# A written-out prologue for the first two rounds of a chunked state-space and feed-forward kernel

**Trace summary.** How to read it: one execution, slowest core, us unless ns; L and a number is a source line. 1 busy time by engine, 2 the same in 40 slices (tenths; PEclk the granted TensorE clock), 3 DMA queues, 4 the chain that set the end, 5 groups by cost and what they waited for, 6 DMA issues and landing times.

```text
span 2240.8 us, 32115 instructions
## 1 busy us (share of the span) xinstructions
PE 2104.5 (94%) x10112; PEld 940.7 (42%) x10112; DVE 1787.0 (80%) x2784; ACT 1616.3 (72%) x3217; POOL 1233.1 (55%) x975
## 2 busy tenths in 40 slices
PE   5789999999999999999999999999999999997976
PEld 2234444444444444444444444444444444443432
DVE  6567787887878888797888878788787888876777
ACT  2556777778777777877778777777877777777666
POOL 0244637466473756646476563746647375664746
PEclk8899999999999999999999999999999999998989
DMA  5320001001010000101000000100101000000000
GB/s 160 107 91 1 29 11 35 23 20 38 1 48 11 29 29 19 38 1 48 10 29 29 19 29 10 36 22 20 38 1 48 10 29 29 20 20 1 38 12 26
DMA packets 14824, 68.14 MB, mean 30 GB/s; under 512 B 1936, under 2 KB 2576, under 8 KB 9408
## 3 DMA queue, kind: packets, MB, share of 16 engines
q1 hardware_dynamic: 14656, 66.10, 8.4%
HBM read 49.32 MB, written 16.78 MB: 29 GB/s over the span
## 4 chain that ended last, share of the span: by engine, by line
PE 74%; issue 9%; DVE 8%; ACT 6%; POOL 1%; DMA 1%; DVEq 0%; ACTq 0%; POOLq 0%; SPq 0%
PE work L1097 9%; PE work L1000 8%; PE work L1001 8%; PE work L1002 8%; PE work L1098 8%; PE work L1085 8%; PE work L1086 7%; PE acc L1002 4%; PE acc L1000 4%; PE acc L1001 4%; DVE ffn_tmp L777 3%; PE work L1119 1%; DVE zT L797 1%; PE work L1131 1%; PE acc L1033 1%
## 5 line engine op out<-in xcount | busy, mean ns | idle before, releaser
L777 DVE SCALAR_TENSOR_TENSOR ffn_tmp<-work,par,ffn_tmp 128x512 f32<-128x512 f32 x768 | 572.2, 745 | 148.2 <-PE work L1086 121.3
L938 POOL TENSOR_TENSOR zT<-zT,tmp 128x512 f32<-128x512 f32 x416 | 542.3, 1315 | 172.3 <-ACT tmp L513 167.9
L931 POOL TENSOR_TENSOR f_ring<-ffn_tmp,f_ring 128x512 f16<-128x512 f32 x256 | 317.5, 1240 | 470.0 <-ACT f_ring L498 470.0
L797 DVE SCALAR_TENSOR_TENSOR zT<-work,par,zT 128x512 f32<-128x512 f32 x544 | 404.5, 744 | 183.3 <-PE work L1098 183.1
L513 ACT ACTIVATE tmp<-work,par 128x512 f32<-128x512 f32 x416 | 284.0, 683 | 252.8 <-PE work L1098 251.6
L1000 PE MATMUL work<-xT_ring,win 128*128 128x512 f16 x1024 | 391.9, 383 | 39.6 <-DVE xT_ring L691 19.3
L1097 PE MATMUL work<-f_ring,q 128*128 128x512 f16 x1024 | 390.1, 381 | 30.3 <-DVE ffn_tmp L777 15.6
L1085 PE MATMUL work<-nT,q 128*128 128x512 f16 x1024 | 390.7, 382 | 15.3 <-ACT zT L506 8.3
L1001 PE MATMUL work<-xT_ring,win 128*128 128x512 f16 x1024 | 391.4, 382 | 0.0
L1002 PE MATMUL work<-xT_ring,win 128*128 128x512 f16 x1024 | 390.9, 382 | 0.0
L1086 PE MATMUL work<-nT,q 128*128 128x512 f16 x1024 | 390.0, 381 | 0.0
(11 more groups left out here) (87 smaller groups left out, 2847.7 us busy)
## 6 DMA issues: line engine op xcount, KB each, us to landing
conv_acc<-xT_dram SPq DMA_DIRECT2D x32, 512.0 KB, 3.7
xr<-x_dram SPq DMA_DIRECT2D x16, 1024.0 KB, 4.9
out_dram<-x1b SPq DMA_DIRECT2D x15, 1024.0 KB, 3.8
x1b<-q_dram SPq DMA_DIRECT2D x4, 1024.0 KB, 4.7
ffn_tmp<-q_dram SPq DMA_DIRECT2D x4, 1024.0 KB, 4.8
x1b<-win_dram SPq DMA_DIRECT2D x2, 1024.0 KB, 8.3
ffn_tmp<-win_dram SPq DMA_DIRECT2D x2, 1024.0 KB, 7.2
x1b<-wout_dram SPq DMA_DIRECT2D x1, 1024.0 KB, 4.9
```

Source lines behind the costliest of these rows:

```text
L777: nc.vector.scalar_tensor_tensor(fa[:, s % 2, :], bank(c, "fc1", (s, g))[:, :], col(COL_S1 + KD * s + g), fa[:, s % 2, :], ALU.mult, ALU.a ...
L797: nc.vector.scalar_tensor_tensor(zT[:, m, :], src[:, :], scale, zT[:, m, :], ALU.mult, ALU.add).then_inc(s_zd, 1)
L931: nc.gpsimd.tensor_tensor(f_ring[:, s % 3, 1, :], fs[:, s % 2, :], f_ring[:, s % 3, 0, :], ALU.subtract).then_inc(s_flo, 1)
L938: nc.gpsimd.tensor_tensor(zT[:, m, :], zT[:, m, :], tmp[:, m - 2, :], ALU.add).then_inc(s_zp, 1)
```

**Starting point.**

| what | value |
| --- | --- |
| time, median of 3 runs (lowest, highest) | 2245.12 us (2242.89, 2245.33) |
| the profiled execution: its own time, span | 2242.57 us, 2240.8 us |
| PE (TensorE) busy over the span | 2104.5 us, 94% |
| DVE (VectorE), ACT (ScalarE), POOL (GpSimd) busy | 80%, 72%, 55% |
| PE busy, 0 to 20, 20 to 40, 40 to 60, 60 to 80 us | 6.96, 16.27, 9.41, 16.98 us |
| PE busy, 80 to 100, 100 to 120, 120 to 140, 140 to 160 us | 10.80, 18.07, 14.86, 19.20 us |
| granted clock in these eight stretches | 1.00, 1.00, 0.53, 0.78, 0.83, 1.00, 0.91, 1.00 |
| one eviction of an x projection by ACT (L443), mean, 0 to 175 us | 680 ns |
| PE busy, 300 to 420 us | 117.52 us of 120 |

**Computes.**

```python
# x: (8, 1024, 512); E = 1024, D_STATE = 16, F = 2048
x_proj, z = split(x @ W_in + b_in, 2)                 # (8, 1024, 1024) each
x_conv = causal_depthwise_conv(x_proj, conv_w, taps=4) + conv_b
def step(h, xt):                                      # 1024 steps, one after the other
    h = tanh(xt @ A + h)
    return h, h @ C.T + Dp * xt
_, s4 = scan(step, 0, x_conv)
x = layernorm(x + (sigmoid(z) * s4) @ W_out + b_out)
# feed-forward part, its int weights scaled by group of 128 rows
h = layernorm(x) * gamma + beta
h = silu(h @ dequant(fc1_q) + fc1_bias) @ dequant(fc2_q) + fc2_bias
x = layernorm(x + x + 0.5 * h)                        # x is the first layernorm's result
```

**Modification.** Rounds 0 and 1 no longer run through the common body; each engine gets its own list for them, and the common body starts with round 2. The inputs of chunks 0 and 1 are loaded whole into two buffers that are idle then (`xr` and `zT`). All eight z projections of chunk 0 go to the four accumulator banks, their tanh values into eight buffers (four in `nT`, four in `zT`). ScalarE makes the high part of three of the six float pieces. The scan of chunk 0 stands on ScalarE beside the x projection of chunk 1, and most of the scan of chunk 1 beside the output projection of chunk 0. GpSimd converts all eight integer pieces and adds the bias to the residual before its first gate. The three parts that only rounds 0 and 1 used (other step numbers, `R.first`, `R.second`) are gone from the body, and helpers take their bank as an argument.

```diff
-        ct_raw = zT[0:3 * NS, 0:2, :].rearrange("p a b -> p (a b)")
+        ct_raw = f_ring[0:3 * NS, 0:2, :, :].rearrange("p a b c -> p (a b c)").bitcast(F32)
+        x_first = [xr, zT]
+        th_nT = nT[:, :, :, :].rearrange("p a b c -> p (a b c)").bitcast(F32)
+        th_first = [th_nT[:, e * TOK:(e + 1) * TOK] if e < KD else zT[:, e - KD, :] for e in range(KE)]
...
-            for r in range(CHUNKS + 3):
+            for r in range(2, CHUNKS + 3):
...
+        HI_ACT = (2, 3, 4)
...
+        def piece_parts(n):
+            kind, k = PIECES[n]
+            raw = stage[n % 2].rearrange("p (a b) -> p a b", a=4)
+            if kind == "wout":
+                hi, lo = (wout[:, q, 4 * k:4 * k + 4, :] for q in range(2))
+            else:
+                at = (0 if kind == "win_x" else E) + k * E // 2
+                hi, lo = (win[:, q, :, at:at + E // 2] for q in range(2))
+            return hi, lo, raw
...
+            def load_first(c):
+                for half in range(2):
+                    k = slice(2 * half, 2 * half + 2)
+                    sp.dma_start(x_first[c][:, k, :], xT_d[c][:, k, :]).then_inc(s_xfirst[c], 16)
             sp.dma_start(par[:, :], par_d).then_inc(s_par, 16)
-            load_xT(0, 0)
+            load_first(0)
             load_piece(0)
-            load_xT(0, 1)
             load_piece(1)
+            load_first(1)
             for dst, src in ((a_sb[:, :, :], a_d), (selu[:, :], selu_d), (selh[:, :, :, :], selh_d),
                              (ct_raw, ct_d), (ident[:, :], ident_d), (bout[:, :], bout_d)):
                 sp.dma_start(dst, src).then_inc(s_const, 16)
             sp.dma_start(b2_sc[:, :], b2_d[0:1, :].rearrange("o (k p) -> p (o k)", p=P),
                          allow_slow_non_contiguous=True).then_inc(s_const, 16)
+            for n in range(2, 4):
+                load_piece(n)
+            sp.wait_ge(s_xlo, 4)
+            sp.dma_start(xr[:, :, :], x_d[0]).then_inc(s_xres_in, 16)
+            for n in range(4, len(PIECES)):
+                load_piece(n)
+            load_xT(2, 0)
+            load_xT(2, 1)
...
+            def x_hi_first(c, k):
+                act.wait_ge(s_xfirst[c], 32)
+                nc.scalar.activation(xT_ring[:, c, 0, k, :], x_first[c][:, k, :], ACT.Copy).then_inc(s_xhi, 1)
+            def piece_hi(n):
+                act.wait_ge(s_stage[n % 2], 16 * (n // 2 + 1))
+                hi, lo, raw = piece_parts(n)
+                nc.scalar.activation(hi, raw, ACT.Copy, scale=W_SCALE).then_inc(s_wact_hi, 1)
...
+            def gate_tanh_first(e):
+                act.wait_ge(s_z_ps, e + 1)
+                if e == 0:
+                    act.wait_ge(s_setup, 4)
+                nc.scalar.activation(th_first[e], acc_bank[e % 4][:, :], ACT.Tanh,
+                                     bias=bz_half[:, e:e + 1], scale=0.5 / W_SCALE).then_inc(s_th, 1)
+            def gate_plus_one_first(e):
+                act.wait_ge(s_th, e + 1)
+                nc.scalar.activation(th_first[e], th_first[e], ACT.Copy, bias=1.0).then_inc(s_th1, 1)
...
             nc.scalar.preload_act_table_set("silu_and_others")
-            for k in range(KD):
-                x_hi(0, 0, k)
-            act.wait_ge(s_par, 16)
-            act.wait_ge(s_setup, 4)
+            def first_rounds():
+                for k in range(KD):
+                    x_hi_first(0, k)
+                act.wait_ge(s_par, 16)
+                act.wait_ge(s_setup, 4)
+                for e in range(KE):
+                    xp_evac(0, e, work[e % 4])
+                    if e == 1:
+                        piece_hi(2)
+                    if e == 4:
+                        piece_hi(3)
+                    if e == 6:
+                        piece_hi(4)
+                    if e in (2, 3):
+                        for k in (2 * e - 4, 2 * e - 3):
+                            x_hi_first(1, k)
+                    if e == 5:
+                        xc_copy(0, 0)
+                        xc_copy(0, 1)
+                for e in range(3):
+                    gate_tanh_first(e)
+                    for q in (2 * e + 2, 2 * e + 3):
+                        xc_copy(0, q)
+                    gate_plus_one_first(e)
+                u_part_evac(0, work[0])
+                carry(0)
+                gate_tanh_first(3)
+                gate_plus_one_first(3)
+                u_evac(0, work[1])
+                for e in range(KE):
+                    for t in range(8 * e, 8 * e + 8):
+                        h_step(0, t)
+                    xp_evac(1, e, work[(e + 2) % 4])
+                gate_tanh_first(4)
+                gate_tanh_first(5)
+                h3_evac(0)
+                gate_tanh_first(6)
+                gate_tanh_first(7)
+                u_part_evac(1, work[2])
+                carry(1)
+                y_hi(0, 0)
+                u_evac(1, work[2])
+                counts = (6, 6, 6, 8, 8, 8, CHAIN_B - 42)
+                for n in range(7):
+                    for t in range(sum(counts[:n]), sum(counts[:n + 1])):
+                        h_step(1, t)
+                    if n < 3:
+                        y_hi(0, n + 1)
+                        xc_copy(1, n)
+                    if n == 3:
+                        xc_copy(1, 3)
+                        x_hi(2, 0, 0)
+                        x_hi(2, 0, 1)
+                    if n == 4:
+                        xc_copy(1, 4)
+                    if n == 5:
+                        xc_copy(1, 5)
+                        x_hi(2, 0, 2)
+                        x_hi(2, 0, 3)
+                xc_copy(1, 6)
+                xc_copy(1, 7)
+                act.wait_ge(s_const, 16 * 7)
+            first_rounds()
             rounds(body)
...
+                if n in HI_ACT:
+                    dve.wait_ge(s_wact_hi, HI_ACT.index(n) + 1)
                 else:
-                    at = 0 if kind == "win_x" else E
-                    at += k * E // 2
-                    hi, lo = (win[:, q, :, at:at + E // 2] for q in range(2))
-                    raw = stage[n % 2].rearrange("p (a b) -> p a b", a=KD)
-                nc.vector.tensor_scalar(hi, raw, W_SCALE, None, ALU.mult).then_inc(s_wconv_hi, 1)
-                dve.wait_ge(s_wconv_hi, n + 1)
+                    nc.vector.tensor_scalar(hi, raw, W_SCALE, None, ALU.mult).then_inc(s_wconv_hi, 1)
+                    dve.wait_ge(s_wconv_hi, n + 1 - sum(q < n for q in HI_ACT))
                 nc.vector.scalar_tensor_tensor(lo, raw, W_SCALE, hi, ALU.mult, ALU.subtract)\
                     .then_inc(s_wconv, 1)
...
+                        if c == 1:
+                            dve.wait_ge(s_U_ps, nth(c - 1, 1, 1))
...
+            def x_lo_first(c, k):
+                dve.wait_ge(s_xhi, nth(c, 4, k + 1))
+                nc.vector.tensor_tensor(xT_ring[:, c, 1, k, :], x_first[c][:, k, :], xT_ring[:, c, 0, k, :],
                                         ALU.subtract).then_inc(s_xlo, 1)
...
-            setup()
-            for n in range(2):
-                for k in (2 * n, 2 * n + 1):
-                    x_lo(0, 0, k)
-                split_piece(n)
+            def conv_pair(c, pair):
+                for j in range(KC):
+                    for i in range(2):
+                        conv_step(c, pair, j, i)
+            def first_rounds():
+                setup()
+                for k in range(KD):
+                    x_lo_first(0, k)
+                split_piece(0)
+                split_piece(1)
+                conv_pair(0, 0)
+                split_piece(2)
+                for pair in range(1, 4):
+                    conv_pair(0, pair)
+                for k in range(KD):
+                    x_lo_first(1, k)
+                split_piece(3)
+                keep_tail(0, 0)
+                keep_tail(0, 1)
+                split_piece(4)
+                setup_ct()
+                for pair in range(4):
+                    conv_pair(1, pair)
+                    if pair == 0:
+                        split_piece(5)
+                    if pair == 2:
+                        h_parts(0)
+                for e in range(KE):
+                    gate_v(0, e, work[e % 2])
+                    if e >= GATE_POOL:
+                        gate(0, e, th_first[e])
+                        y_hi(0, e)
+                    if e == 4:
+                        x_lo(2, 0, 0)
+                        x_lo(2, 0, 1)
+                keep_tail(1, 0)
+                x_lo(2, 0, 2)
+                x_lo(2, 0, 3)
+            first_rounds()
             rounds(body)
...
+            for n in range(N_FLOAT, len(PIECES)):
+                ffn_weights(n)
+            for t in range(TT):
+                x_bias(0, t)
+            gate(0, 0, th_first[0])
+            for e in range(1, GATE_POOL):
+                gate(0, e, th_first[e])
+                y_lo(0, e - 1)
+            for e in range(GATE_POOL - 1, KE):
+                y_lo(0, e)
             rounds(body)
...
```

(103 more changed lines are left out.)

109 lines of the change are left out of this document (46 added, 63 removed).

**Estimate beforehand.** TensorE bounds the kernel from round 2 on, so the gain is round 2's earlier start: a chain through scan, GpSimd's gate and output steps puts it at about 135 instead of 157 us, 22 us earlier: 2223 us, between 2208 and 2237.

**After the run.** Faster: a run takes 0.5% less time than it did.

| what | before | changed |
| --- | --- | --- |
| time, median of 6 runs each | 2244.92 us (2241.84 to 2247.03) | 2232.61 us (2231.0 to 2238.07) |
| ratio of the times | | 0.995, 95% interval 0.9937 to 0.9963 |
| profiled execution, span | 2240.8 us | 2229.2 us |
| first matmul of chunk 0 | 13.04 us | 13.51 us |
| first output step of chunk 0 | 108.44 us | 101.50 us |

The kernel became faster by about 12 us. Round 2 starts 11.3 us earlier in the trace and the span is 11.6 us shorter, so nearly all of the gain arises in the first two rounds and none is given back later. The times in the last four rows are each read from one profiled execution.

A forecast was written before the change was run, and what follows sets the result against it.

The forecast's parts named there:

- The step that this rests on: Rounds 0 and 1: 11.1 us of input waits vanish, z projections fill gaps, a chain through VectorE, ScalarE and GpSimd remains.
- The start of the third round before the change: Start of round 2 in the old kernel, put at about 157 us from chunk 2's second input half landing at 154.3 us.
- The term that was mis-sized: the output steps: Chunk 0's output projection: eight steps at 2.6 to 3 us each, plus about 4 us for a fallen clock, ending near 133 us.
- The wait in front of the first gate: GpSimd before chunk 0's first gate: eight conversions of 2.1 us and four bias adds of 1.38 us, free at about 104 us.
- the estimate of VectorE's work ahead of it: VectorE before chunk 0's scan: about 36 us for splits and first convolution from about 14.5 us, so scan starts near 58 us.
- the price of a convolution: Convolution on VectorE: about 26 us a chunk, at 0.86 us for a tap.
- the forecast 91 us: VectorE, chunk 1: the second convolution ends at about 91 us.
- The strongest way to the other side: GpSimd's conversions and chunk 2's late input pile up with the second scan, clock stays cold: round 2 at 157 us, 2245 us.
- The late input: Chunk 2's input: requested near 109 us after the second scan's input is selected, converted between scan steps near 134 us.

**Why the direction was right and the gain half of what was forecast.**

The kernel was forecast to be 22 us faster (2223 us, between 2208 and 2237) and became 12.3 us faster (2244.9 to 2232.6 us). The main cause of the shortfall is a loop between the engines in the eight output steps of chunk 0: with TensorE's order changed there and nothing else, the kernel took 2215.4 us, 17 us less.

**Why it is faster at all.** From the third round on the kernel is bound by TensorE (busy for 117.5 of 120 us from 300 to 420 us before, 116.4 after) and was not touched, so the change is worth what it moves the start of that round: 153.7 us before, 142.4 us after, 11.3 of the 11.6 us between the spans. Two parts of the change carry that, each shown by undoing it alone. With the input of chunk 1 loaded only after chunk 0's scan input was selected, as before the change, the kernel took 2241.1 us, 8.5 us more (10.4 us by the profiled spans). With the eight z projections of chunk 0 behind the scan instead of in TensorE's gaps it took 2240.1 us, 7.5 us more. The two sum to more than the gain of 12.3 us, so they overlap, or other parts of the change cost a few us; that was not resolved. TensorE's idle time between its first matmul and the third round went from 33.6 us to 26.2 us, and its busy time there from 107.0 to 102.7 us, since less of the same work ran at the low clock (granted 1.00 instead of 0.53 from 40 to 60 us). With a start 0.5 us later these two make the 11.3 us.

**The step that this rests on was right.** The forecast said that the waits for the two halves of an input (11.1 us) go away and that z projections fill gaps, and that what is left is a chain through VectorE, ScalarE and GpSimd to the first gate. That chain is in the trace, with the bias adds of GpSimd as the last thing ahead of the first gate.

**The start of the third round before the change was read 3.3 us too late.** The forecast took it from the landing of the second half of chunk 2's input (154.3 us) and said about 157 us. TensorE began the round on the first half at 153.7 us and lost only 0.65 us waiting for the second. So 3.3 of the 22 us were never there to be won.

**The term that was mis-sized: the output steps.** The forecast gave the eight output steps 2.6 to 3 us each and 4 us for a low clock, 25 to 28 us in all. They took 40.9 us, from 101.5 to 142.4. Counted from the first gate, the forecast had 31 us to the third round (104 to 135) and the trace has 44.7 (97.7 to 142.4): 13.7 us too few behind the gate and 6.3 too many ahead of it make 7.4 us, and with the 3.3 us above they are the 10.7 us by which 22 differs from 11.3. The forecast treated the output steps as a pipeline limited by its slowest engine. But the prologue put the product with C for tile k+2 behind output step k on TensorE, and the low part of tile k+1 behind the gate of tile k+2 on GpSimd. So step k+1 waited for step k, a product, one VectorE and two GpSimd operations, and its turns cost more idle stretches (10.3 us in five waits), and the first three steps ran for the most part at the low clock (0.43 us a matmul instead of 0.22). With each product issued one output step earlier and the selection of the next scan input ahead of them all, and nothing else changed, the eight steps took 24.8 us and the kernel 2215.4 us: 17 us less by the medians, 15.5 us by the spans. That is more than the shortfall of 9.7 us. The loop does not need GpSimd's conversions: with these taken out and the order kept, the eight steps still took 39.1 us.

**The wait in front of the first gate was named, but its cause was half understood.** The forecast had the first gate wait for eight conversions and four bias adds on GpSimd until about 104 us; it came at 97.7 us. The scan of chunk 0 started at 50.05 us, not near 58 us, since the estimate of VectorE's work ahead of it was 8 us too long: the first convolution ended at 42.2 us, not at 50.5. Most of this is the price of a convolution, forecast as 26 us a chunk from a mean of 0.86 us for one step. Undisturbed it takes 4.9 us a pair of tiles, about 20 us: the steps overlap a little, a quarter of them (those with one input) are shorter, and in the kernel before the mean held four steps beside GpSimd's conversions that took 7.24 us instead of 2.73. In its place came a cost that the forecast had not counted there: while GpSimd converts, VectorE's convolution steps go at half their speed, 10.0 us a pair of tiles instead of 5.0. The second convolution ended at 89.3 us, near the forecast 91 us, by luck: two errors cancel. With the conversions and their loads taken out (the feed-forward weights, then other ones, were copied by DMA, and the bias adds ran at 50 us) the kernel took 2214.2 us, 18.4 us less by the medians and 16.6 us by the spans, and the first output step came 14.5 us earlier: 9.3 us of it because that convolution ended earlier, 5.2 us because the gate followed it sooner. Moving the bias adds alone to a time when GpSimd was idle gave about 2 us, hardly clear of the noise, and not their 4.9 us: they ran beside VectorE's convolution there and stretched 3.75 us of it to 7.7 us.

The Trainium skill, SBUF — State Buffer, in the section "SBUF: two separate sides", says that VectorE and GpSimd arbitrate for one pair of ports as an "exclusive lock", not a split of the bandwidth, and names as VectorE's side of it instructions in a two-port mode, or with two SBUF inputs against a GpSimd instruction that reads SBUF. The trace agrees for the steps with two inputs, which took 4.42 us for four instead of 2.73 beside a conversion of about 2 us. The single-input step was stretched as well, 2.58 us for two instead of 1.00; that it runs in a two-port mode would fit, but no row shows the mode.

**The strongest way to the other side** was that GpSimd's conversions, the late input of chunk 2 and a cold clock through the output steps take back everything (2245 us). Conversions and clock did cost much: without the conversions the kernel took 16.6 us less by the spans, and the clock granted from 80 to 140 us was 0.76 to 0.86. The late input did not bind: its second half was converted while output steps were still running, and TensorE went from the last of these into the third round without a wait.

Not settled: how the 17 us of TensorE's order divide between the products with C and the earlier selection, and what the changed order and the missing conversions give together. Neither was run. The selection may well be needed for part of it: with both moved, the input of chunk 2 was requested 12.6 us earlier and converted only 2.8 us before the third round used it.

**What to carry to other kernels.**

When a prologue is written out by hand, follow one item around all engines' lists: if the work for item k+2 stands behind the consumer of item k on one engine, and the last stage of k+1 behind the first stage of k+2 on another, the pipeline has become a loop, and its price is the sum of the stages and not the slowest of them (here turns of 10.3 and 8.1 us, where the output step itself needs 2.6 us at full clock). The sign in the profile is a stretch in which no engine is near full (busy from 100 to 120 us: TensorE 11.2, VectorE 1.5, ScalarE 8.7, GpSimd 6.3 us of 20). And before work is moved onto GpSimd because it is idle there, look at what VectorE does at that time. Last, a mean over a long stretch hides such a slowdown: take the time of one instruction from rows in which nothing disturbs it, and the disturbed ones apart.

**What the runs showed of the hardware that was not expected.**

- GpSimd's conversions (1.9 to 2.2 us each) doubled VectorE's convolution time beside them, 10.0 us against 5.0 us for eight instructions, with DMA at 286 GB/s beside the slow ones and 282 GB/s beside the others. Beside GpSimd's bias adds six such instructions took 7.7 us against 3.75, and the four adds were stretched too, 7.33 us against 4.92.
- A VectorE instruction on 128x8 elements (0.17 us alone) took 13.47 us beside eight GpSimd fills of 1.81 us that followed one another directly: it did not get its turn between them, and ended when the last of them did.
- An idle stretch costs twice. After the 10.2 us wait and also after waits of only 3.9 and 3.4 us, each of which followed other idle time shortly before, TensorE's matmuls ran at 0.43 us, the lower of its two clock levels, for about 8, 8 and all of the 12 matmuls of an output step before returning to 0.22 us. After the waits of 0.7 to 1.3 us between the later steps they stayed at 0.22 us.
